# One-hots of repeated-class edges in the leading chunks: columns outside, node numbers side by side

### Which function is being tuned?

```python
e = leaky_relu(a_src[src] + a_dst[dst], negative_slope=0.2)
ee = exp(e - e_max[dst])
denom = segment_sum(ee, dst, num_segments=M)
alpha = ee / (denom[dst] + 1e-16)
agg = segment_sum(h[src] * alpha[:, :, None], dst, num_segments=M)
...
hh = gelu(x @ W1[ei] + b1[ei]); out = out + g[..., None] * (hh @ W2[ei] + b2[ei])
```

### What was edited?

For the 17 leading sets VectorE writes the one-hots as (column, number): 16 columns of one half-set side by side, each column's 64 or 128 numbers contiguous. The first operand is the float32 row of node numbers, the second the class number of each column, repeated along the numbers. Four instructions a set replace eight, with the same number of elements. TensorE's products read contiguous operands. The late sets stay as they were.

```diff
+            row_part = [spare[1 + s][:, 0:PAIRS * P * GC].rearrange("p (k c v) -> p k c v", k=2, v=P) for s in range(2)]
+            row_off = [spare[3][:, s * PAIRS * T * GC:(s + 1) * PAIRS * T * GC].rearrange("p (k c v) -> p k c v", k=2, v=T) for s in range(2)]
...
+                    def count_rows(s, at, done):
+                        cols = bass.ds(at * (2 * GC), 2 * GC)
+                        for b in range(2):
+                            for out, k, V in ((row_off, 1, T), (row_part, 0, P)):
+                                ins = nc.vector.tensor_tensor(out[s][:, b], node_no[:, 0:V].unsqueeze(1).to_broadcast([P, 2 * GC, V]),
+                                                              kept[:, k, b, cols].unsqueeze(2).to_broadcast([P, 2 * GC, V]), ALU.is_equal)
                         ins.then_inc(done, 1)
...
-                            count_hots((g + 1) % 2, r * RG + g + 1, same_hot)
+                            count_rows((g + 1) % 2, r * RG + g + 1, same_hot)
...
-                        count_hots(0, 0, same_hot)
+                        count_rows(0, 0, same_hot)
...
+                    def count_early(s, b, opens, closes):
+                        for c in range(2 * GC):
+                            ins = nc.tensor.matmul(HIST, row_part[s][:, b, c, :], row_off[s][:, b, c, :], start=(opens and c == 0),
+                                                   stop=(closes and c == 2 * GC - 1), skip_group_check=True)
+                        return ins
...
-                                        count(g % 2, range(PAIRS // 2), True, False)
+                                        count_early(g % 2, 0, True, False)
                                     output(u + e - 1, e - 1)
                                     if e == 2:
-                                        count(g % 2, range(PAIRS // 2, PAIRS), False, True).then_inc(same_used, 1)
+                                        count_early(g % 2, 1, False, True).then_inc(same_used, 1)
...
-                        count((EARLY_SETS - 1) % 2, range(PAIRS), True, True).then_inc(same_used, 1)
+                        count_early((EARLY_SETS - 1) % 2, 0, True, False)
+                        count_early((EARLY_SETS - 1) % 2, 1, False, True).then_inc(same_used, 1)
```

More of the change, by code:

```diff
@@ L1221, in count_hots @@
                         ins.then_inc(done, 1)
+                    def count_rows(s, at, done):
[4 more added lines that the diff above has]
+                                                              kept[:, k, b, cols].unsqueeze(2).to_broadcast([P, 2 * GC, V]), ALU.is_equal)
+                        ins.then_inc(done, 1)
                     def add_counts(used, number):
```

### Where does the old version spend its time?

The page is one execution under the profiler, slowest core; times in us unless marked ns, Lnnn a source line. Parts: engine busy times, 40 slices in busy tenths (PEclk is TensorE's granted clock), DMA queues, the critical chain, the costliest instruction groups (busy, mean ns, idle before and its releaser), DMA issues. The chain is left out here.

```text
span 3701.0 us, 55128 instructions
## 1 busy us (share of the span) xinstructions
PE 2732.4 (74%) x16350; PEld 1679.7 (45%) x16350; DVE 2369.3 (64%) x4532; ACT 1369.6 (37%) x2278; POOL 1087.6 (29%) x1035
## 2 busy tenths in 40 slices
PE   0442123999999999955888785246999999949994
PEld 0332122444444444424665564244655555526662
DVE  9999797787888878776444446794444444433333
ACT  5310100777777878753344341033000000012221
POOL 0000103777773000001655565000111111114442
PEclk9999999999999999975898895557999999969997
DMA  5999895554545445431111111342333333324446
GB/s 194 355 368 410 321 396 192 182 198 176 187 175 196 186 174 201 158 100 29 43 45 42 42 42 16 104 161 81 104 104 103 108 108 103 108 70 124 126 122 195
DMA packets 233854, 568.88 MB, mean 154 GB/s; under 512 B 52113, under 2 KB 93944, under 8 KB 225134
## 3 DMA queue, kind: packets, MB, share of 16 engines
q1 hardware_dynamic: 146006, 376.34, 29.7%
q10 hardware_dynamic: 56152, 163.80, 11.8%
q0 software_dynamic: 31552, 27.13, 3.3%
HBM read 443.12 MB, written 125.87 MB: 154 GB/s over the span
## 5 line engine op out<-in xcount | busy, mean ns | idle before, releaser
L1881 PE MATMUL at_out<-at_pt,top_H 128*128 128x512 f32 x2048 | 931.7, 601 | 34.8 <-ACT at_agg L1733 29.8
L1723 ACT ACTIVATE at_rl<-at_qrow,at_less,at_steep 128x512 f32<-128x512 f32 x1024 | 741.5, 804 | 89.6 <-DVE at_pt L1809 49.6
L1809 DVE SCALAR_TENSOR_TENSOR at_pt<-at_rl,at_turned 128x1024 f32<-128x1024 f32 x512 | 626.2, 1223 | 157.2 <-PE at_out L1881 80.7
L2098 PE MATMUL at_out<-at_parts,at_a 128*128 128x387 bf16 x4096 | 689.3, 328 | 28.8 <-DVE at_parts L2171 15.7
L1881 PEld LDWEIGHTS at_out<-at_pt,top_H 128*128 128x128 f32 x2048 | 373.0, 190 | 439.2 <-issue 396.6
L2098 PEld LDWEIGHTS at_out<-at_parts,at_a 128*128 128x128 fp8e4 x4096 | 399.4, 98 | 305.6 <-issue 36.8
L903 POOL DMA_INDIRECT rec<-at_part x304 | 384.2, 1264 | 104.9 <-issue 93.2
L1161 POOL DMA_INDIRECT edges_GT<-tab,gat_RC x320 | 339.9, 1062 | 237.0 <-DMA edges_GT<-tab,gat_RC 153.0
L2046 POOL DMA_INDIRECT slots<-at_Y,at_dest x128 | 123.2, 962 | 650.7 <-DVEq L2276 614.6
L648 PE MATMUL pack_bp<-top_weights,sort_recs 128*128 128x8 bf16 x1696 | 76.0, 170 | 233.4 <-DMA sort_recs<-in_adj_dram 233.4
L2549 PE MATMUL ex_hp<-ex_XS,ex_WB 128*128 128x512 f32 (+1 forms) x472 | 217.7, 598 | 1.9 <-DMA ex_WB<-wts 1.9
(11 more groups left out here) (551 smaller groups left out, 3695.4 us busy)
## 6 DMA issues: line engine op xcount, KB each, us to landing
sort_recs<-in_adj_dram SPq DMA_DIRECT2D x212, 512.0 KB, 8.9
at_adj<-in_adj_dram SPq DMA_DIRECT2D x192, 512.0 KB
adjT<-at_turned ACTq DMA_DIRECT2D x64, 1024.0 KB
at_a<-adjT SPq DMA_DIRECT2D x128, 512.0 KB
bucket_raw<-in_adj_dram ACTq DMA_DIRECT2D x120, 512.0 KB, 10.2
ex_WB<-wts SPq DMA_DIRECT2D x42, 533.0 KB
y<-f_YB ACTq DMA_DIRECT2D x64, 256.0 KB
f_YB<-y SPq DMA_DIRECT2D x16, 1024.0 KB, 10.4
```

What stands on the lines that cost most here:

```text
L1723: ins = nc.scalar.activation(RL[v % NBUF][:, k, :], qrow[:], ACT.Relu, bias=less[:], scale=steep[:, u:u + 1])
L1809: nc.vector.scalar_tensor_tensor(out=PT[v % NBUF][:], in0=RL[v % NBUF][:], scalar=1.0, in1=AT[v // VP % 2][:, 2 * (v % VP):2 * (v % VP) + ...
L1881: ins = nc.tensor.matmul(OUT[:], H[:, u, :], PT[v % NBUF][:, k, :], start=(u == 0), stop=(u == T - 1))
L2098: ins = nc.tensor.matmul(OUT[:, g, x, 0:3 * D1], ones[c % NBUF][:, j, x * P:(x + 1) * P], parts[:, u].rearrange("p k d -> p (k d)"), start ...
```

### What were the times without the change?

| what | value |
|---|---|
| time, median of 3 | 3635.25 us (3634.53 to 3635.91) |
| the profiled execution's span | 3701.0 us |
| edges stage, gathers of GpSimd from / last count product | 1734.3 us / 2348.2 us |
| busy, 1900 to 2000 us: PE, DVE, ACT, POOL | 80.4, 42.1, 41.4, 60.0 us |
| granted clock, 1900 to 2000 us | 0.85 |
| busy, 2100 to 2200 us: PE, DVE, ACT, POOL | 75.5, 39.2, 38.7, 61.0 us |
| busy, 2300 to 2400 us: PE, DVE, ACT, POOL | 29.4, 74.6, 6.9, 6.3 us |

### What happened to the run time?

New time over old: 1.0138, so slower.

The kernel with the change takes 3686.39 us (median of 4 runs), the kernel before 3635.58 us: a ratio of 1.0138, 95% interval 1.0125 to 1.015, so about 51 us slower. That is the way the prediction named, more than three times as far, and beyond its range.

The account below looks back on a forecast made before the run. It took gathers to set the leading chunks' pace at least as much as TensorE. Gather delays of 1.4 us over 16 chunks, 22 us, less about 7 us of TensorE's lag, gave +15 us: 3650 us, between 3618 and 3672.

Parts of the forecast that it names:

- the way the prediction named: Whole kernel: slower, at chance 0.55, against same 0.20 and faster 0.25.
- TensorE's saving: Count products of the 17 sets: 129 ns each falls to 45 ns, some 2.7 us a set, 46 us of TensorE.
- VectorE's one-hots: Each of the 17 sets: four instructions make about 6.9 us in place of 4.4, 2.5 us more a set.
- the room: Leading chunks: VectorE, under half busy, can take the added 2.5 us a set.
- The gathers were taken to set the pace at least as much as TensorE: Leading chunks: GpSimd's sixteen gathers a chunk and TensorE, about 80% busy, run at nearly one pace of 28 us.
- the size of the hold-up: Leading chunks' gathers: some 2 to 3 us a chunk under long one-hots, about 1 under short; net 1.4, 22 us over 16.
- about 7 us of TensorE's lag that its shorter work gives back: Leading chunks: TensorE's shorter work returns about 7 us of its lag, set against the 22 us of gather delay.
- The other side: Most chunks: TensorE sets the pace, gathers hide delays, about half of 46 us comes out, near 3613 us; faster 0.25.
- the float32 node numbers: New one-hots on VectorE: reading float32 node numbers, as line 1180 does, 2048 elements take 2.29 us.

### Why was the prediction right about the way and wrong about the size?

**The cause.** The change costs 51 us because the new one-hot instructions of VectorE, 1.22 and 2.29 us long, hold up GpSimd's gathers, and the gathers set the pace of the leading chunks. In the trace three gathers of each set end 0.82 to 0.83 us after one of these instructions, and take up to 3.04 us in place of 0.95. So the gathers of a leading chunk lost 3.5 us, where they had lost 0.4 under the eight short instructions of 0.42 and 0.68 us. Over the stage the gathers were busy 388.4 us in place of 336.1, and the stage was 51.7 us longer. With the new one-hots alone, TensorE reading as before, the kernel took 3687.7 us; with the new products alone, 3633.6 beside 3634.0 for the kernel before (each of the two does the full work, but sums wrong elements). With the new instructions cut into pieces of 256 elements, VectorE worked 19 us longer and the kernel was 27 us faster than with the change, so it is not VectorE's own time that is paid for.

**Steps that held.** TensorE's saving was put at 2.7 us a set and measured 2.8 (129 to 40 ns a product). VectorE's one-hots were put at 6.9 us a set and measured 7.0, and VectorE had the room: it waited for gathered rows 133 us after as it had 118 before. The gathers were taken to set the pace at least as much as TensorE; they set it alone, since VectorE waited for them in each of the 16 leading chunks and the time did not move when TensorE had 48 us less to do.

**The steps that failed, both in the sum.** First, the size of the hold-up: "some 2 to 3 us a chunk" under long instructions, "about 1" under the short ones, and a net of 1.4 us a chunk, 22 us. The long ones cost 3.5 us a leading chunk, the short ones 0.4, and the net was 3.1 us (a chunk took 30.7 in place of 27.6 us), 52 us over the 17 sets. Both prices were off, and each made the net too small. Each set has two instructions of 2.29 us, and the gathers that met them took 1.90 and 3.03 us, 1.0 and 2.1 us too much; a third gather met the first instruction of the set, of 1.22 us, and lost up to 0.8 us. Under the old instructions of 0.42 and 0.68 us little is left to wait for when a gather comes.

Second, "about 7 us of TensorE's lag that its shorter work gives back". No run shows this term. A lag could be seen only in the one profile of the kernel before, whose span was 65 us above the timed median. In it ScalarE waited 70.9 us in 14 waits, before it copied TensorE's results out, for something that the trace does not name, and from the ninth leading chunk on VectorE waited for no gathered rows. In a second profile of the unchanged kernel, of 3630.1 us, none of those waits of ScalarE is there, and VectorE waited for gathered rows in every leading chunk. With the new products alone nothing came back. What disturbed the first profile stays open. Seventeen sets at 3 us a set with nothing to set against them are the 51 us.

**The other side.** The rival in which TensorE sets the pace and half of its 46 us comes out, 3613 us, fell with the new products alone: 48 us less of TensorE's time, ratio 1.0 (0.9991 to 1.001).

**Why the instructions got longer.** The prediction put it down to the float32 node numbers. With bfloat16 numbers the instructions still took 2285 and 1220 ns, and the kernel 3686.3 us, so the layout brings the slowness even without float32. An addition of float32 tensors that repeats nothing is as slow (2292 ns for 2048 elements), so the size was right and the reason half of it: narrower node numbers alone would not have saved the change. The Trainium skill (VectorE: DVE Perf Modes, What auto-detection actually checks) gives a two-source instruction the doubled rate only if every tensor is 16-bit with step one or minus one; the trace agrees, with 685 ns for 1024 bfloat16 elements where all run side by side along the inner dimension and 1220 ns where one is repeated along it.

The Trainium skill also says (GPSIMD Engine Reference, Key points) that GpSimd shares its SBUF interfaces with VectorE and contends with instructions of two SBUF inputs; the trace agrees, with gathers of 1.90 and 3.03 us in place of 0.95 under the new one-hots, which read two SBUF operands.

### What carries over to other kernels?

Where GpSimd's gathers set the pace, the length of each two-input instruction of VectorE that runs beside them is a cost, though VectorE itself waits for the gathers: count how much a gather can lose to each one. Cutting the instructions into short pieces helps in part: here it gave back 27 us, about half of the loss. Before laying data out for TensorE, ask which engine writes it and at what rate; here 48 us of TensorE's time were worth nothing and 2.6 us more a set on an engine with slack cost 3 us a set. And compare the profile's span with the timed median before resting a term on a lag that the profile shows.

### What was not expected of the hardware?

Cutting each set's four instructions into 24 pieces did not free all gathers. With pieces of 0.42 us one after another, two gathers of the chunk shown passed between them (1.03 and 1.04 us), and the one that started 5.8 us into the run of 24 took 3.17 us and ended 0.83 us after the last piece. The 17 sets of that trace divide by when a gather starts: 53 gathers that started 2.9 us or more before the end of such a run took 1.20 us at most, and the 13 that started 0.28 to 2.67 us before it ended 0.82 to 0.83 us after it, past the ends of the pieces between. Those last 2.7 us hold about the last eight pieces. Why gathers pass between the earlier pieces and not between these, though the pieces have the same size, is not shown by these runs.
